# Zero stores on one queue, a six-tile output buffer, grouped bias sums and another way to a parity table

### What does this kernel compute?

```python
gate_logits = x @ w_gate
gate_probs = jax.nn.softmax(gate_logits, axis=-1)
topk_vals, topk_idx = jax.lax.top_k(gate_probs, K)              # K = 2 of E = 8
...
gu = jnp.einsum('bsd,edh->ebsh', x, w_gate_up)
g, u = jnp.split(gu, 2, axis=-1)
act = jax.nn.silu(g) * u
expert_out = jnp.einsum('ebsf,efd->ebsd', act, w_down)
return jnp.einsum('bse,ebsd->bsd', gate_probs, expert_out)
...
outs = jnp.zeros_like(t).at[b_ids, tok].add(ao)                 # t is the normalized stream
y = t + outs
mu = jnp.mean(y, axis=-1, keepdims=True)
var = jnp.var(y, axis=-1, keepdims=True)
yn = (y - mu) * jax.lax.rsqrt(var + 1e-05) * ln_g + ln_b
return jnp.transpose(yn, (1, 0, 2))                             # plus the residual stream
```

### Which lines change?

All eight stores of zeros are issued by SyncE, and ScalarE's four are taken out. The table of weight places is computed on VectorE by eight floating-point steps over 128 x 43 elements and one copy, in the place of two integer steps over 1 x 43. The output buffer has six tiles instead of eighteen: tile t uses place t % 6, and from tile 6 on ScalarE waits, before it writes a place, until the place's earlier store has landed. The 18 bias sums of GpSimd become three of six tiles each, each behind the sixth tile of its group.

```diff
@@ -313,7 +313,7 @@
         aofm = view(wexp, 4052, 2, 2, D)
         aofr = view(wexp, 5076, 2, 2, D)
 
-        o1 = view(big, 0, TILES, D)
+        o1 = view(big, 0, GT, D)
         aofl = view(big, 2 * TILES * D, TILES, D)
         ys_slot, gates = tok[:, :, 0:2].bitcast(i32), tok[:, :, 2:4]
 
@@ -417,7 +417,7 @@
                 sp.dma_start(vrest[:, s, :], v0_d[b * SEQ + P:b * SEQ + P + KR, :].unsqueeze(0).to_broadcast([CH0, KR, INNER])).then_inc(S(f"v0_ld{s}"), 16)
 
             sp.wait_ge(S("dve_did"), DID["pads_ready"])
-            for e in range(EXPERTS // 2):
+            for e in range(EXPERTS):
                 end = sp.value_load(pad_tab[0:1, e:e + 1], min_val=e * REGION, max_val=e * REGION + ROWS)
                 sp.dma_start(xs_d[ds(end, P), :], zeros[:, :]).then_inc(S("zero_st"), 16)
             for r in range(RING):
@@ -507,9 +507,9 @@
             for t in range(TILES):
                 sp.wait_ge(S("out_ready"), t + 1)
                 if t < TILES - 1:
-                    sp.dma_start(out.rearrange("s b d -> b s d")[t * GB:(t + 1) * GB, :, :], o1[:, t, :]).then_inc(S(f"out_st{t % GT}"), 16)
+                    sp.dma_start(out.rearrange("s b d -> b s d")[t * GB:(t + 1) * GB, :, :], o1[:, t % GT, :]).then_inc(S(f"out_st{t % GT}"), 16)
                 else:
-                    sp.dma_start(out.rearrange("s b d -> b s d")[SEQ - LASTB:SEQ, :, :], o1[0:LASTB * IMAGES, t, :]).then_inc(S(f"out_st{t % GT}"), 16)
+                    sp.dma_start(out.rearrange("s b d -> b s d")[SEQ - LASTB:SEQ, :, :], o1[0:LASTB * IMAGES, t % GT, :]).then_inc(S(f"out_st{t % GT}"), 16)
             for n in range(GT):
                 sp.wait_ge(S(f"out_st{n}"), 16 * GROUPS)
 
@@ -589,9 +589,9 @@
                     add_bias1(ds(b, 1), 1)
             add_bias1(slice(IMAGES, TILES), TILES - IMAGES).then_inc(S("pool_did"), 1)
 
-            for t in range(TILES):
-                pool.wait_ge(S("x3_ready"), t + 1)
-                nc.gpsimd.tensor_tensor(h[:, t, :], h[:, t, :], rowv[:, 4, :], ALU.add).then_inc(S("h3_ready"), 1)
+            for g in range(GROUPS):
+                pool.wait_ge(S("x3_ready"), (g + 1) * GT)
+                nc.gpsimd.tensor_tensor(h[:, g * GT:(g + 1) * GT, :], h[:, g * GT:(g + 1) * GT, :], rowv[:, 4, :].unsqueeze(1).to_broadcast([P, GT, D]), ALU.add).then_inc(S("h3_ready"), 1)
 
             pool.wait_ge(S("hgT_ready"), 2 * TILES + 4)
             with pool.Fori(0, PAIRS // 2) as i:
@@ -599,10 +599,10 @@
                     p_ = 2 * i + s
                     pool.wait_ge(S("qkvf_ps"), p_ + 1)
                     nc.gpsimd.tensor_copy(hgp[:, s, :, :, :], hgT[:, :, ds(2 * p_, 2), 0:SEQ]).then_inc(S("hgp_ready"), 1)
-            pool.wait_ge(S("h3_ready"), TILES)
+            pool.wait_ge(S("h3_ready"), GROUPS)
             for t in range(TILES):
                 pool.wait_ge(S("o1_ready"), t + 1)
-                nc.gpsimd.tensor_tensor(o1[:, t, :], o1[:, t, :], h[:, t, :], ALU.add).then_inc(S("out_ready"), 1)
+                nc.gpsimd.tensor_tensor(o1[:, t % GT, :], o1[:, t % GT, :], h[:, t, :], ALU.add).then_inc(S("out_ready"), 1)
         @block.scalar
         def _(act):
 
@@ -733,10 +733,6 @@
             keep_x2T(IMAGES, 7)
             act.wait_ge(S("dve_did"), DID["gmix_ready"])
             nc.scalar.activation(gmix, gmix, ACT.Exp).then_inc(S("act_did"), 1)
-            act.wait_ge(S("dve_did"), DID["pads_ready"])
-            for e in range(EXPERTS // 2, EXPERTS):
-                end = act.value_load(pad_tab[0:1, e:e + 1], min_val=e * REGION, max_val=e * REGION + ROWS)
-                act.dma_start(xs_d[ds(end, P), :], zeros[:, :]).then_inc(S("zero_st"), 16)
 
             act.sem_inc(S("xsT_ready"), 2)
             act.sem_inc(S("sil_ready"), 2)
@@ -966,7 +962,9 @@
             def norm5(p_):
                 act.wait_ge(S("scale_ready"), TILES + p_ + 1)
                 for t in (2 * p_, 2 * p_ + 1):
-                    nc.scalar.activation(o1[:, t, :], psum[:, t % GT, 0:D], ACT.Identity, bias=mvg[:, t % GT, 0:1], scale=rg[:, t % GT:t % GT + 1]).then_inc(S("y_read"), 1)
+                    if t >= GT:
+                        act.wait_ge(S(f"out_st{t % GT}"), 16 * (t // GT))
+                    nc.scalar.activation(o1[:, t % GT, :], psum[:, t % GT, 0:D], ACT.Identity, bias=mvg[:, t % GT, 0:1], scale=rg[:, t % GT:t % GT + 1]).then_inc(S("y_read"), 1)
 
             root5(0)
             for p_ in range(1, TILES // 2):
@@ -1226,8 +1224,12 @@
             step(nc.vector.tensor_scalar(ej2, ej, float(REGION), None, ALU.mult))
             step(nc.vector.scalar_tensor_tensor(out=moe_tab[:, 2, :], in0=fromj[0:1, :], scalar=float(P), in1=ej2[0:1, :], op0=ALU.mult, op1=ALU.add))
 
-            step(nc.vector.tensor_scalar(moe_tab[:, 1, :], moe_tab[:, 0, :], 1, None, ALU.bitwise_and))
-            step(nc.vector.tensor_scalar(moe_tab[:, 1, :], moe_tab[:, 1, :], float(EXPW), None, ALU.mult))
+            step(nc.vector.tensor_scalar(ej2, ej, 1.0, None, ALU.is_ge))
+            for e in range(2, EXPERTS):
+                step(nc.vector.scalar_tensor_tensor(out=ej2, in0=ej, scalar=float(e), in1=ej2, op0=ALU.is_ge,
+                                                    op1=ALU.add if e % 2 else ALU.subtract, **({} if e % 2 else {"reverse1": True})))
+            step(nc.vector.tensor_scalar(ej2, ej2, -float(EXPW), float(EXPW), ALU.mult, ALU.add))
+            step(nc.vector.tensor_copy(moe_tab[:, 1, :], ej2[0:1, :]))
             step(nc.vector.tensor_scalar(end_tab[:, :], endf[0:1, :], 2.0, 2.0, ALU.mult, ALU.add))
             dve.sem_inc(S("dve_did"), 1)
 
@@ -1566,7 +1568,7 @@
             def gain5(p_):
                 for t in (2 * p_, 2 * p_ + 1):
                     dve.wait_ge(S("y_read"), t + 1)
-                    nc.vector.tensor_tensor(o1[:, t, :], o1[:, t, :], rowv[:, 3, :], ALU.mult).then_inc(S("o1_ready"), 1)
+                    nc.vector.tensor_tensor(o1[:, t % GT, :], o1[:, t % GT, :], rowv[:, 3, :], ALU.mult).then_inc(S("o1_ready"), 1)
 
             for p_ in range(TILES // 2 + 2):
                 if p_ < TILES // 2:
```

### Where does the old version spend its time?

One profiled execution on the slowest core, in us unless ns is written; L12 is line 12 of the kernel. 1 busy time (PEld: TensorE's weight loads), 2 busy tenths in 40 slices (PEclk: granted clock), 3 DMA queues, 4 the chain that ended last, 5 costly groups with the idle time before them and its releaser, 6 DMA issues.

```text
span 1138.2 us, 22399 instructions
## 1 busy us (share of the span) xinstructions
PE 990.1 (87%) x7332; PEld 799.7 (70%) x7332; DVE 661.9 (58%) x1589; ACT 432.4 (38%) x900; POOL 331.5 (29%) x269
## 2 busy tenths in 40 slices
PE   7589979989569999999999999679799999786764
PEld 6468857777458888888888888545467777575543
DVE  0476626667764444444444444379588888464556
ACT  1145546565112222222222222135367777463314
POOL 0000000122533606066060600172245555131104
PEclk9799989999679999999999999889899999896977
DMA  7401135232256144142330000154201111200253
GB/s 277 150 37 56 46 114 176 86 110 76 79 178 213 34 156 151 48 151 55 140 140 29 29 29 24 35 163 133 83 21 37 42 42 42 82 27 33 91 159 113
DMA packets 68780, 104.85 MB, mean 92 GB/s; under 512 B 15093, under 2 KB 53717, under 8 KB 66365
## 3 DMA queue, kind: packets, MB, share of 16 engines
q1 hardware_dynamic: 51613, 54.97, 15.8%
q0 software_dynamic: 5904, 34.61, 8.6%
q10 hardware_dynamic: 11184, 14.20, 3.4%
HBM read 74.60 MB, written 30.41 MB: 92 GB/s over the span
## 4 chain that ended last, share of the span: by engine, by line
PE 71%; DVE 14%; DMA 5%; issue 4%; ACT 3%; POOL 1%; SPq 0%; DVEq 0%; POOLq 0%; ACTq 0%
PE psum L1768 21%; PE psum L1783 11%; PE psum L1621 6%; PE psum L1858 5%; PE psum L1883 4%; PE psum L1776 3%; PE psum L1896 3%; PE psum L1905 1%; DMA h_scratch<-wexp 1%; PE psum L1685 1%; PE psum L1996 1%; PE psum L1912 1%; PE psum L1938 1%; PE psum L1600 1%; DVE work L1074 1%
## 5 line engine op out<-in xcount | busy, mean ns | idle before, releaser
L1254 DVE TENSOR_TENSOR work<-work,psum 128x512 f32<-128x512 f32 x86 | 59.1, 687 | 213.7 <-ACT work L756 213.7
L1768 PE MATMUL psum<-w_high,xT_high 128*128 x344 | 138.8, 404 | 1.1 <-DVE xT_low L1248 1.1
L1768 PE MATMUL psum<-w_low,xT_high 128*128 x344 | 135.3, 393 | 0.0
L1768 PE MATMUL psum<-w_high,xT_low 128*128 x344 | 135.1, 393 | 0.0
L756 ACT ACTIVATE work<-psum 128x512 f32<-128x512 f32 x86 | 51.6, 599 | 206.8 <-PE psum L1768 206.8
L1783 PE MATMUL psum<-w_high,hidT_high 128*128 x344 | 103.4, 301 | 0.6 <-DVE hidT_low L1261 0.6
L1783 PE MATMUL psum<-w_low,hidT_high 128*128 x344 | 96.1, 279 | 0.0
L1783 PE MATMUL psum<-w_high,hidT_low 128*128 x344 | 95.9, 279 | 0.0
L550 POOL TENSOR_TENSOR w_low<-big,w_high 128x6144 fp32r<-128x6144 f32 x7 | 94.2, 13458 | 0.6
L548 POOL CAST w_high<-big 128x6144 fp32r<-128x6144 f32 x7 | 37.2, 5319 | 187.7 <-PE psum L1783 177.6
L1768 PEld LDWEIGHTS psum<-w_low,xT_high 128*128 128x128 f32 x344 | 65.0, 189 | 14.0
(11 more groups left out here) (291 smaller groups left out, 2285.2 us busy)
## 6 DMA issues: line engine op xcount, KB each, us to landing
big<-in_w_gu POOLq DMA_DIRECT2D x7, 2048.0 KB, 8.4
work<-v_scratch SPq DMA_DIRECT2D x32, 256.0 KB
big<-in_w_down POOLq DMA_DIRECT2D x7, 1024.0 KB, 11.0
work<-slot_in_scratch SPq DMA_DIRECT2D x43, 128.0 KB, 2.1
slot_out_scratch<-work ACTq DMA_DIRECT2D x43, 128.0 KB, 1.7
v_scratch<-work SPq DMA_DIRECT2D x18, 256.0 KB, 2.0
work<-in_rope SPq DMA_DIRECT2D x18, 192.0 KB, 2.4
work<-in_patches SPq DMA_DIRECT2D x4, 768.0 KB, 7.6
```

The source lines that it names most:

```text
L1254: nc.vector.tensor_tensor(hid[:, s, :], sil[:, s, :], psum[:, 2 * s + 1, :], ALU.mult).then_inc(S("hid_ready"), 1)
L1768: m = nc.tensor.matmul(psum[:, 2 * half + a, :], f32r(x_[:, s, k, :]), f32r(w_[:, ds(at + k * 2 * F + a * F + half * 512, 512)]), start=(k ...
```

### How fast was the old version?

| | |
|---|---|
| time, median of three runs | 1141.09 us (1140.05 to 1143.13) |
| the profiled execution | 1140.05 us, span 1138.2 us |
| TensorE busy | 990.1 us (87%) |
| VectorE busy | 661.9 us (58%) |
| ScalarE busy | 432.4 us (38%) |
| GpSimd busy | 331.5 us (29%) |
| chain that ended last | PE 71%, DVE 14%, DMA 5%, issue 4%, ACT 3%, POOL 1% |
| mean DMA rate | 92 GB/s |

### What did the forecast say?

The prediction took the expert stage's start, where TensorE waits behind SyncE's zero stores, and the output stage as the places that carry the change: 1141.1 + 4.9 (stores) + 0.4 (output waits) = 1146.4 us, range 1143.7 to 1148.9.

### Faster or slower?

The edit cost 0.64% of the run time.

The kernel with the change took 1149.29 us (median of 11 runs, 1145.83 to 1152.46), and the kernel before, in the runs beside them, 1142.31 us (1136.91 to 1145.37). The ratio is 1.0064, with a 95% interval of 1.0049 to 1.0081: 0.64% slower, or about 7.3 us (5.6 to 9.2).

A forecast was written before the change was run, and what follows sets the result against it.

The forecast's parts named there:

- Grouped bias sums: Third normalization: the grouped sums on GpSimd run while it has nothing else to do, so they add 0.
- Zero stores on one queue: Expert stage start: four more stores on SyncE's queue add 5.3 us at 1.33 us pitch, or 4.5; 4.9 taken.
- the faster case: SyncE's zero stores: with register loads of 289 ns, not 494, the pitch is about 1.13 us, the addition 4.5 us.
- Seven more table steps: Before the expert stage: 1.4 us more on VectorE, tables ready near 316.8 us, hidden by SyncE's store wait, adding nothing.
- Six-tile output buffer: Output stage: a store lands just as its place is wanted, 6.4 us against 5.88 + 0.5; 0.4 us for small waits.
- A longer idle time costs no clock at the expert stage: Expert stage start: the granted clock before it is already the lower level, 0.50, so longer idling costs no more clock.

### Why was the prediction too low?

The forecast was 1146.4 us, or 5.3 us more than before, in a range of 1143.7 to 1148.9; measured were 1149.29 us against 1142.31 us of the kernel before in the runs beside it, by the ratio of 1.0064 about 7.3 us more. The direction was right. Of the 2.9 us between forecast and measurement, 1.2 us is the kernel before, whose median was higher in the longer series than the 1141.09 us at hand; what makes the added time itself too small is a step that failed.

The failed step is the one that gave the grouped bias sums a cost of 0, "while GpSimd has nothing else to do". It asked whether GpSimd had time and not what VectorE does meanwhile. **The slowdown has two causes: the grouped bias sums (+4.6 us when made alone in the kernel before, interval 2.9 to 6.3) and the eight zero stores on one queue (+3.7 us alone, 1.6 to 5.8).** Together that is 8.3 us, within the interval of the whole change, 5.6 to 9.2 us. The whole change with only the bias sums put back to 18 single ones cost 4.8 us (2.9 to 6.7). That leaves 2.5 us for the grouped sums within the whole change, so how large each of the two is there stays open within these intervals.

- **Grouped bias sums, forecast 0: wrong.** GpSimd did 18 sums of 0.72 us before and three of 3.43 us after. VectorE's short product in the third normalization (128x2 elements, two SBUF operands, 160 ns long) starts about 2 us into each of the first two grouped sums and ends only when the sum ends, 1.47 us later. ScalarE's next normalization and then TensorE's router products wait for it. Twice 1.31 us are lost that way; the third sum comes after the last product. TensorE's granted clock, 1.00 (2.4 GHz) through that stage before, was 0.72 on average over the six microseconds behind the first stall, where TensorE had stood idle for some 1.5 us, so part of them was granted at the lower level, 1.2 GHz. With the grouped sums alone the stage grew from 29.7 to 33.4 us: 2.6 us of stall, and 1.1 us that I put down to the clock, which no run isolates. In the profile of the whole change, with the same two stalls, the clock fell behind both and the stage grew to 35.1 us.
- **What makes it is the pair of instructions, as two runs show.** With the same bytes at the same times in sums of one tile, the product was 160 to 163 ns long and the kernel took what it took before (ratio 0.9991). It had the luck to begin 0.11 us before a sum's end both times it met a burst. In the output stage of the kernel before, a product of the same kind that began earlier in a sum of one tile ended only behind that sum and took up to 489 ns. So a short sum holds it back as well, and what grouping changed is how much of a sum can be left to wait for: 1.45 us here. With the grouped sums kept and the product written with one SBUF operand and a scalar per partition, each of the two products in its place took 203 to 215 ns, in the midst of a grouped sum as elsewhere, and the kernel again took the time of before (0.9997). The Trainium skill, in "SBUF — State Buffer", section "Who interferes with whom", states that a VectorE instruction with two SBUF inputs contends with a GpSimd instruction that reads SBUF, while one with at most one SBUF input, outside the two-port modes, does not. By that rule the trace agrees, with 1466 and 1468 against 160 ns for the first kind and unchanged lengths for the sum with a PSUM operand (0.42 us), the statistics (0.43 us) and the reciprocal (0.15 us).
- **Zero stores on one queue, forecast 4.9 us: right in mechanism, somewhat high.** The wait for the zero stores still ends last, and each added store moves it. From the addresses to the first expert product the traces have 3.9 to 4.0 us more than before, with the whole change and with the stores moved alone. The eight stores came 1.21 us apart on average, not 1.33, and landed in 1.8 us, not 2.2. The last three came 1.09 us apart behind register loads of 0.27 us, near the faster case that the forecast had named (1.13 us, with loads of 0.289 us); why the loads became shorter, no run isolates. That TensorE gives none of this back was right too: the 43 slot tiles took the same time in both profiles within 0.6 us (406.3 before and 406.9 after, from the first gate and up product to the start of the last down product).
- **Seven more table steps, forecast 0: right in this change.** The seven steps took 1.7 us, 1.4 forecast (7.7 us from the addresses to the last step, 6.0 before). The tables were ready at 318.0 us, and SyncE waited for its stores until 319.9 + 1.8 = 321.7. It holds only because the stores came later: with four stores on each queue the same steps delayed the first expert product by 0.9 us, 0.3 us in SyncE's wait for the tables and some 0.45 us more because VectorE's long subtractions began and ended later.
- **Six-tile output buffer, forecast 0.4 us: right in size.** The forecast had a store land just as its place was wanted again, and it did not quite: ScalarE waited eight times for an earlier store, 2.8 us in all and up to 0.7 us at once. The stage from first normalization to last store took only 0.2 us more (18.9 to 19.1 us), as GpSimd's pace of 1.96 us a pair hides the waits. The kernel with the buffer and the new table alone took 1.0011 times as long as before (0.9996 to 1.0025), not told from no change.
- **A longer idle time costs no clock at the expert stage: right.** The granted clock ahead of it was 0.50 both before and after.

### What carries over to other kernels?

Ask of every instruction moved or lengthened on GpSimd which VectorE instructions with two SBUF operands fall into its time and who waits for them: here a 128x2 product lasted nine times its length and held up a stage on TensorE's path. Where such a product is short and urgent, keep GpSimd's instructions short, even where one long one takes less time (3.43 us against 4.15 for six), as the product then waits at most for the rest of a short one, or give the product one SBUF operand. An issue queue whose last store releases a stage is paid for per store, here about 1 us for each of the four added, so spreading such stores over idle queues is worth its instructions.

### What did the runs show of the hardware that I had not expected?

- A product of two SBUF operands on VectorE, begun beside a GpSimd sum, ended within 0.03 us of the sum's end in both profiles in which the sums were grouped and the product had two such operands: 1.46 to 1.47 us in place of 0.16. Beside six sums back to back, one every 0.69 us, the same product took 0.16 us; it began 0.11 us before the end of one of them. In the output stage of the kernel before, such a product that began 0.47 us before the end of a single sum took 0.49 us and ended 0.02 us behind it. At the end of that stage GpSimd's sums and VectorE's gain products of 128x256, two SBUF operands each, ran side by side, and both grew: the last three products from 0.41 to 0.94 us, the sums beside them from 0.72 to between 0.90 and 0.98 us.
- A stall of 1.3 us on VectorE, behind which TensorE stood idle for some 1.5 us, was followed by a stretch in which its granted clock was 0.72 on average in place of 1.00, and two groups of four matmuls took 1.5 us each there, where such a group took 1.03 us just ahead of the stall.
- Zero stores of 128 KB landed in 1.8 us when one queue issued them 1.21 us apart on average, and in 2.0 to 2.2 us when two queues issued them at once, 1.3 us apart on each.
